# A fused six-layer attention kernel: the instruction order of four engines replaced, with reciprocal-root steps set between wide VectorE operations

## What was changed

No operation is taken out and none is added; the lists of the four compute engines are written in another order, and a few functions are cut in parts that can be placed apart: the mask matmul is its own function, the last feed-forward matmul goes by chunk, the pairs of 64-row copies and adds go one by one, and the softmax sum and its reciprocal are two calls. The nine root steps of half 0 are set one by one between other VectorE operations; of half 1, steps 0 and 1 are, and 2 to 8 stay together. `first_rows(1)` (the second sequence's transposed rows) moves ahead of the loops of TensorE and ScalarE. The stage offsets are renumbered from 5..8 and the like to 0..4. The diff is cut: the four loops are shown as they read after it, with a plus before the lines that moved or are new, and the lines taken out, which stand in the kernel before, are left out.

```diff
+            def mask(n):
+
+                wait(pe, W.centred, n)
+                mm(p_s[:], ident_b[:], wmask[:, n // CPU % TPB, :], start=True, stop=False, skip_group_check=True)
+
...
+            def ffn_out(u, c):
+
+                w = FCH[c]
+                if c == 0:
+                    wait(pe, W.v_out, turns["v"])
+                    wait(pe, W.x_next, 2 * turns["out"])
+                    turns["out"] += 1
+                wait(pe, gate_done[c], u + 1)
+                ins = mm(p_v[:, 0:TILE], w2[0:w, (u // NT) % 2, c, :], hid[0:w, c, :],
+                         start=(c == 0), stop=(c == len(FCH) - 1))
+                if c == len(FCH) - 1:
+                    ins.then_inc(W.w2_done, 1)
...
+            first_rows(1)
+            for i in range(UNITS + 4):
+                for u in at(i, 2):
                     probs_transposed(CPU * u)
+                for u in at(i, 4):
+                    ffn_out(u, 0)
+                for u in at(i, 1):
                     transposes(CPU * u, 1)
+                for u in at(i, 4):
+                    ffn_out(u, 1)
+                    ffn_out(u, 2)
+                for u in at(i, 1):
+                    mask(CPU * u)
+                for u in at(i, 3):
                     centred_rows(u)
+                for u in at(i, 2):
+                    attend(CPU * u)
+                for u in at(i, 1):
+                    transposes(CPU * u, 0)
                     project_high(CPU * u, 2)
+                for u in at(i, 0):
+                    project_high(CPU * u, 1)
+                    project_low(CPU * u, 1)
+                for u in at(i, 1):
                     project_low(CPU * u, 2)
+                for u in at(i, 0):
+                    project_high(CPU * u, 0)
+                    project_low(CPU * u, 0)
+                for u in last_units(i, 4):
+                    finish(u)
+                for u in at(i, 2):
+                    probs_transposed(CPU * u + 1)
+                for u in at(i, 1):
+                    scores(CPU * u)
+                for u in at(i, 3):
+                    rows_back(u)
+                for u in at(i, 1):
+                    transposes(CPU * u + 1, 1)
                     project_high(CPU * u + 1, 2)
                     project_low(CPU * u + 1, 2)
+                    transposes(CPU * u + 1, 0)
+                for u in at(i, 0):
+                    project_high(CPU * u + 1, 1)
+                for u in at(i, 3):
+                    hidden(u, 1)
+                    hidden(u, 0)
+                for u in at(i, 0):
+                    project_low(CPU * u + 1, 1)
+                for u in at(i, 1):
+                    mask(CPU * u + 1)
+                    scores(CPU * u + 1)
+                for u in at(i, 2):
                     attend(CPU * u + 1)
+                for u in at(i, 0):
                     project_high(CPU * u + 1, 0)
                     project_low(CPU * u + 1, 0)
+                for u in at(i, 2):
+                    out_projection(u, 0)
+                for u in at(i, 3):
+                    hidden(u, 2)
+                for u in at(i, 2):
                     out_projection(u, 1)
...
                 v.tensor_tensor(x_tok[:, k, :], x_tok[:, k, :], p_q[:, 128 * k:128 * k + 128], ALU.add
                                 ).then_inc(W.fin_add, 1)
+            for i in range(UNITS + 4):
+                for u in at(i, 1):
                     root(CPU * u, 5, 6)
+                for u in at(i, 4):
+                    gate(u, 0)
+                for u in at(i, 2):
+                    softmax_top(CPU * u + 1)
+                for u in at(i, 1):
                     root(CPU * u, 6, 7)
+                for u in at(i, 2):
                     softmax_centre(CPU * u + 1)
+                    softmax_total(CPU * u)
+                for u in at(i, 1):
+                    root(CPU * u, 7, 8)
+                for u in at(i, 2):
+                    softmax_inverse(CPU * u)
+                for u in at(i, 1):
+                    root(CPU * u, 8, ROOT)
+                    rotate_cos(CPU * u + 1, 1)
+                    rotate_sin(CPU * u + 1, 1)
+                for u in at(i, 2):
+                    softmax_total(CPU * u + 1)
+                for u in at(i, 1):
+                    norms(CPU * u + 1, 1)
+                for u in at(i, 4):
                     gate(u, 2)
+                for u in at(i, 3):
+                    add_attention(u, 0)
+                    add_attention(u, 1)
+                for u in at(i, 1):
+                    norms(CPU * u + 1, 0)
+                for u in at(i, 4):
+                    add_ffn(u, 1)
+                    add_ffn(u, 0)
+                for u in at(i, 1, 2):
+                    root(CPU * u + 1, 0, 1)
+                for u in at(i, 2):
+                    softmax_inverse(CPU * u + 1)
+                for u in at(i, 3):
+                    variance(u)
+                for u in at(i, 1):
                     rotate_cos(CPU * u + 1, 0)
+                for u in at(i, 0):
+                    split_later_rows(u)
+                for u in at(i, 1, 2):
+                    root(CPU * u + 1, 1, 2)
+                for u in at(i, 1):
                     rotate_sin(CPU * u + 1, 0)
+                for u in at(i, 1, 2):
+                    root(CPU * u + 1, 2, ROOT)
+                for u in at(i, 0):
+                    rotate_sin(CPU * u, 1)
+                    norms(CPU * u, 1)
+                    norms(CPU * u, 0)
+                for u in at(i, 3):
+                    normalise(u)
+                for u in last_units(i, 4):
+                    finish(u)
+                for u in at(i, 0):
+                    rotate_cos(CPU * u, 1)
+                    root(CPU * u, 0, 1)
+                for u in at(i, 1):
                     softmax_top(CPU * u)
+                for u in at(i, 0):
+                    root(CPU * u, 1, 2)
+                for u in at(i, 1):
                     softmax_centre(CPU * u)
+                for u in at(i, 0):
+                    root(CPU * u, 2, 3)
+                    rotate_cos(CPU * u, 0)
+                    root(CPU * u, 3, 4)
                     rotate_sin(CPU * u, 0)
+                    root(CPU * u, 4, 5)
+                for u in at(i, 3):
                     gate(u, 1)
...
+            first_rows(1)
+            for i in range(UNITS + 4):
+                for u in at(i, 1):
                     square(CPU * u + 1, 1)
+                for u in at(i, 3):
+                    outputs(CPU * u + 1)
+                for u in at(i, 2):
+                    exponents(CPU * u + 1)
+                for u in at(i, 4):
+                    gelu(u, 2)
+                for u in at(i, 1):
+                    square(CPU * u + 1, 0)
+                for u in at(i, 2):
+                    probs_out(CPU * u, 0)
+                    probs_out(CPU * u, 1)
+                    split_next_weights(u, 1)
+                for u in at(i, 1):
+                    halo(CPU * u)
+                for u in at(i, 3):
+                    ffn_squares(u)
+                for u in at(i, 1):
+                    keys(CPU * u)
+                for u in at(i, 0):
                     split_later_rows(u)
+                for u in at(i, 2):
+                    outputs(CPU * u)
+                for u in at(i, 1):
+                    queries(CPU * u, 1)
+                    queries(CPU * u, 0)
+                for u in at(i, 0):
+                    square(CPU * u, 1)
+                for u in at(i, 1):
                     values(CPU * u)
+                for u in at(i, 0):
+                    square(CPU * u, 0)
+                for u in at(i, 3):
+                    scaled_rows(u)
+                for u in at(i, 2):
+                    probs_out(CPU * u + 1, 1)
+                    probs_out(CPU * u + 1, 0)
+                for u in at(i, 1):
+                    split_next_weights(u, 0)
+                    halo(CPU * u + 1)
+                    keys(CPU * u + 1)
                     values(CPU * u + 1)
+                    queries(CPU * u + 1, 0)
+                    queries(CPU * u + 1, 1)
+                for u in at(i, 3):
+                    gelu(u, 1)
+                    gelu(u, 0)
+                for u in at(i, 1):
                     exponents(CPU * u)
...
                 if next_tables(u):
                     tables(u // NT + 1)
+            for i in range(UNITS + 2):
+                for u in at(i, 1):
                     norm(CPU * u, 0)
+                    add(CPU * u + 1, 1)
+                for u in at(i, 2):
+                    scale(CPU * u + 1)
+                for u in at(i, 1):
                     add(CPU * u + 1, 0)
+                    norm(CPU * u + 1, 1)
                     norm(CPU * u + 1, 0)
+                for u in at(i, 2):
+                    split_next_weights(u, 1)
+                for u in at(i, 1):
+                    split_next_weights(u, 0)
+                for u in at(i, 0):
```

(122 more changed lines are left out.)

111 lines of the change are left out of this document (1 added, 110 removed).

## The computation

```python
x = x + small_attention(_layernorm(x))              # causal, 16-wide q and k, values are x itself
x = x + _L0_ffn_ref(_layernorm(x), ...)             # six layers, DEPTH = 6:
    for i in range(DEPTH):
        x = attn_layer(shift_tokens(x), Wqkv[i], q_scale[i], k_scale[i], Wo[i]) + x
        x = ffn_layer(shift_tokens(x), ln_g[i], ln_b[i], W1[i], b1[i], W2[i], b2[i]) + x

def attn_layer(x, Wqkv, qs, ksc, Wo):               # x: 256 tokens x 128; 16 heads of 64
    qkv = x @ Wqkv
    q, k, v = jnp.split(qkv, 3, -1)
    q = l2norm(q) * qs
    k = l2norm(k) * ksc
    q = q * cos * scale + rotate_half(q) * sin * scale
    k = k * cos * inv + rotate_half(k) * sin * inv
    out = local_attention(q, k, v)                  # windows of 32, each sees itself and the one before
    return out @ Wo

def ffn_layer(x, g, bln, W1, b1, W2, b2):           # hidden width 341
    xn = (x - mu) / jnp.sqrt(var + 1e-05) * g + bln
    hg = xn @ W1 + b1
    a, gate = jnp.split(hg, 2, -1)
    return a * jax.nn.gelu(gate, approximate=False) @ W2 + b2
```

## Where the time went without the edit

| | before |
|---|---|
| measured time, median | 487.56 us |
| profiled execution, span of its slowest core | 485.4 us |
| TensorE busy (weight loads apart) | 448.8 us, 92% |
| VectorE busy | 432.7 us, 89% |
| ScalarE busy | 399.4 us, 82% |
| GpSimd busy | 327.5 us, 67% |
| spans of the eight cores | 482.9 to 485.4 us |
| mean granted TensorE clock of the cores | 0.983 to 0.989 |

### Its profile

How to read it: one execution, slowest core, us unless ns; L and a number is a source line. 1 busy time by engine, 2 the same in 40 slices (tenths; PEclk the granted TensorE clock), 3 DMA queues, 4 the chain that set the end, 5 groups by cost and what they waited for, 6 DMA issues and landing times.

```text
span 485.4 us, 14593 instructions; the slowest of 8 cores (482.9 to 485.4 us)
## 1 busy us (share of the span) xinstructions
PE 448.8 (92%) x5158; PEld 367.6 (76%) x5158; DVE 432.7 (89%) x1238; ACT 399.4 (82%) x775; POOL 327.5 (67%) x299
## 2 busy tenths in 40 slices
PE   9847779999999999999999999999999999999975
PEld 7735668788788778778788778778878877878873
DVE  3789999999999999999999999999999999999744
ACT  3626769989899889999989999989899888888851
POOL 5467786885886875877876867867868775576300
PEclk9989999999999999999999999999999999999988
DMA  6632100271100360100351100450110410110100
GB/s 179 171 100 77 45 18 19 61 215 33 46 18 18 84 194 29 48 18 18 108 172 28 47 22 13 127 168 14 46 34 2 131 35 1 46 34 3 51 7 12
DMA packets 20403, 30.21 MB, mean 62 GB/s; under 512 B 2158, under 2 KB 12396, under 8 KB 19692
## 3 DMA queue, kind: packets, MB, share of 16 engines
q1 hardware_dynamic: 19532, 27.70, 19.5%
q10 hardware_dynamic: 800, 1.57, 1.2%
HBM read 18.00 MB, written 0.26 MB: 38 GB/s over the span
## 4 chain that ended last, share of the span: by engine, by line
PE 32%; DVE 29%; POOL 17%; issue 13%; ACT 6%; DMA 1%; DVEq 1%; SPq 0%; POOLq 0%; ACTq 0%
POOL rotated L1149 10%; POOL rotated L1137 6%; PE bank L451 5%; PE bank L421 5%; PE bank L380 4%; DVE turned L710 4%; DVE ssq L715 4%; DVE rotated L698 3%; PE bank L402 3%; PE bank L381 3%; PE bank L387 3%; DVE total L768 3%; ACT squares L968 2%; PE bank L433 2%; DVE hid L795 2%
## 5 line engine op out<-in xcount | busy, mean ns | idle before, releaser
L1149 POOL TENSOR_TENSOR rotated<-rotated,root_y 128x512 f32<-128x512 f32 x96 | 99.3, 1045 | 105.5 <-DVE root_y L612 101.7
L1137 POOL TENSOR_TENSOR rotated<-rotated,turned 128x512 f32<-128x512 f32 x96 | 123.1, 1283 | 0.7 <-DVE rotated L698 0.2
L968 ACT ACTIVATE squares<-bank 128x512 f32<-128x512 f32 x96 | 56.7, 594 | 26.9 <-PE bank L387 26.8
L380 PE MATMUL bank<-w_lo,xs_hi 128*128 128x512 f32 x144 | 65.9, 457 | 6.5 <-DVE rotated L698 5.6
L402 PE MATMUL bank<-ident,rotated 128*128 128x128 f32 x384 | 59.4, 280 | 10.0 <-POOL rotated L1149 9.9
L698 DVE TENSOR_TENSOR rotated<-bank,tab 128x512 f32<-128x512 f32 x96 | 65.6, 683 | 1.4 <-ACT squares L968 0.5
L890 ACT ACTIVATE pt<-bank 64x512 f32<-64x512 f32 x96 | 56.9, 592 | 11.2 <-PE bank L433 8.9
L710 DVE TENSOR_TENSOR turned<-bank,tab 128x512 f32<-128x512 f32 x96 | 63.3, 680 | 1.0 <-issue 0.5
L715 DVE TENSOR_REDUCE ssq<-squares 128x8 f32<-128x512 f32 x96 | 62.9, 676 | 0.0
L402 PEld LDWEIGHTS bank<-ident,rotated 128*128 128x128 f32 x384 | 42.9, 141 | 25.8 <-POOL rotated L1149 22.8
L451 PEld LDWEIGHTS bank<-pt,vring 128*64 128x64 f32 x1536 | 51.0, 137 | 14.2 <-issue 11.8
(11 more groups left out here) (116 smaller groups left out, 876.0 us busy)
## 6 DMA issues: line engine op xcount, KB each, us to landing
vring<-vring SPq DMA_DIRECT2D x48, 192.0 KB, 2.5
raw<-in_wqkv SPq DMA_DIRECT2D x5, 1536.0 KB, 8.6
wo<-in_wo SPq DMA_DIRECT2D x6, 512.0 KB, 6.2
w<-in_w SPq DMA_DIRECT2D x6, 341.0 KB
raw<-in_wqkv ACTq DMA_DIRECT2D x2, 768.0 KB, 9.1
vring<-vring SPq DMA_DIRECT2D x24, 64.0 KB, 2.3
qks<-in_qks SPq DMA_DIRECT2D x6, 128.0 KB, 3.3
w<-in_w SPq DMA_DIRECT2D x6, 128.0 KB
```

Source lines behind the costliest of these rows:

```text
L380: mm(dst[:], xh, w_lo[:, buf, cols], start=True, stop=False)
L1137: gp.tensor_tensor(x, x, turned[:, n % 2, s, :], ALU.add).then_inc((W.add_q, W.add_k)[s], 1)
L1149: gp.tensor_tensor(x, x, root_y[:, n % 2, HPC * s:HPC * s + HPC].unsqueeze(2).to_broadcast([128, HPC, DH]), ALU.mult).then_inc((W.norm_q, ...
```

## Measured

Run time went up by 11.0%.

| | before | after |
|---|---|---|
| measured time, median | 487.5 us | 541.1 us |
| ratio to before, 95% interval | | 1.110 (1.108 to 1.112) |
| span of the slowest core | 485.4 us | 538.7 us |
| TensorE / VectorE busy on that core | 448.8 / 432.7 us | 496.1 / 497.1 us |
| ScalarE / GpSimd busy on that core | 399.4 / 327.5 us | 411.5 / 328.1 us |

The change made the kernel 11% slower. Of the 53 us, 42 lie between the first and the last scaling (1.79 us in each of 23.5 units) and 9.7 ahead of the first; the rest is behind the last. VectorE executes the same 1,238 instructions and is busy for 64 us more, so instructions of it must have become longer.

A forecast was written before the change was run, and what follows sets the result against it. The prediction took VectorE's list as the bound, TensorE close behind and binding afterwards. 24 units at 0.6 us saved and a 1.5 us later start gave 487.6 - 14.4 + 1.5 = 474.7 us; predicted 475, 80% between 465 and 487 us.

The forecast's parts named there:

- VectorE's list as the bound of the kernel: Steady part before the change: VectorE busy 63.4 of 67 us, its longest listed wait a fraction of a microsecond in fifteen units.
- a root step with an independent operation behind it at 0.09 us instead of 0.19: VectorE's root chain: interleaving eight steps of half 0, two of half 1 and the reciprocals saves 1.2 us a unit.
- the price of the moved steps: VectorE's interleaved root steps: about 0.8 us saved on eight of half 0, 0.2 on two of half 1.
- TensorE as the new bound: Steady units: TensorE, covered 17.5 us a unit, holds the new period at 17.25 us, 0.6 less, with waits handed round.
- the start: Before unit 0: both engines now wait for the second sequence's norm, adding about 1.5 us.
- strongest way to the slow side: TensorE's new list meets norms and copies later, losing 0.5 us more a unit: 500 us; slower by over 2%: 0.10.

## Review

### Why the prediction was wrong

The main cause: VectorE's small steps of the reciprocal root (16 or 17 columns, all operands in SBUF) are held while GpSimd executes an instruction that reads SBUF, and the new order sets them beside GpSimd's 1.0 and 1.3 us instructions. With GpSimd's adds, norms and scalings left out, fills of about equal length (1.33 and 1.10 us) that read nothing in their place, and nothing else touched, the changed kernel took 485.4 instead of 541.1 us; the same replacement in the kernel before moved it from 487.5 to 489.9. In the changed kernel's trace each of the 112 root steps that overlap a GpSimd operation took 0.41 us or more, and none of the other 338 more than 0.18 us.

The Trainium skill, page "SBUF — State Buffer", section "Who interferes with whom", says that VectorE and GpSimd share one pair of SBUF ports: a VectorE instruction with two SBUF inputs contends with a GpSimd instruction that reads SBUF and not with one that only writes, while one in a two-port mode contends with GpSimd without that exception, and whichever comes first has the pair to its end. The runs agree: beside the fills a two-input root step fell from 720 to 170 ns on average, while a one-source step with nothing but fills beside it took 461 ns, and 167 when it got a second SBUF input. That it is here VectorE that waits, with GpSimd's add at 1.28 us before and after, agrees too; in which mode a one-source step runs no row shows.

Point by point:

- The forecast took VectorE's list as the bound of the kernel. Right, before and after. VectorE was covered 95% and then 98% of a steady window and waited for nobody.
- It took a root step with an independent operation behind it at 0.09 us instead of 0.19, so that 1.2 us of VectorE's time would go in each unit and its period become 16.7 us. The gain is there when the holds are taken out, though its size is not measured alone. (The 0.19 is an average; steps that wait for one another start 0.21 us apart.) With GpSimd writing only and all root steps in the two-input form, the new order ran at 16.74 us a unit and took 468.4 us; the old order with the same fills took 489.9 us at 17.88 us a unit, but with its first two root steps in the one-source form. By the means of these steps there (294, 250 and 221 ns against about 165 unheld) up to 10 of the 21 us can be due to the form, an estimate; that leaves 11 us or more for the order.
- The step that failed is the price of the moved steps. I took 0.09 us from a place where GpSimd was idle, and used it at places where GpSimd runs; the sum had no term for what GpSimd does beside them. In the changed kernel the second root step behind the product that releases GpSimd's add took 1.12 us at one place and 1.28 us at another. Four groups of root steps and the split of the state, which also has two SBUF inputs, grew together from 37.5 to 123.6 us, 3.6 us a unit, against the 1.2 us saved; the period rose from 17.77 to 19.56 us.
- The profile before had held the warning. GpSimd waited 64.4 us in fifteen units for the end of the root chain. The forecast used that row to show that GpSimd is not the bound; it also meant that GpSimd stood still while the chain ran, which is why eight steps took only 0.17 us each. GpSimd's timeline before has the gap, from 261.92 to 264.51 us, around the chain that ran from 262.81 to 264.43:

```profile
260.64 1.28 POOL L1137 TENSOR_TENSOR rotated<-rotated,turned 128x512 f32<-128x512 f32 x1
264.51 1.04 POOL L1149 TENSOR_TENSOR rotated<-rotated,root_y 128x512 f32<-128x512 f32 x1 [2.59 <-DVE root_y L612]
```

- Adding one reading GpSimd instruction of 1.04 us ahead of the norms of half 1, where GpSimd idles while that half's chain runs, made the kernel before 14.3 us slower.
- It took TensorE as the new bound, at 17.25 us a unit. Not borne out: the new order freed of most holds (fills, all root steps with two inputs) ran at 16.74 us, below that, with VectorE still at 98% of its windows. In that run TensorE was covered for 64.5 of 67 us, 16.1 us a unit, against 17.5 in the kernel before for the same matmuls: so part of the 17.5 was matmuls drawn out and no need of TensorE's.
- It put the start at 1.5 us. Too small: VectorE's first rotary product came at 30.1 instead of 28.3 us, and GpSimd's first scaling at 54.8 instead of 45.1 us, 9.7 us later. With fills and two-input root steps it came at 50.4, so about 4.4 of these went with the holds and 5.3 stayed with the new order.
- Its strongest way to the slow side was TensorE meeting norms and copies late, for 500 us. The time did end on the slow side, but by another road. Late norms and copies are not what made it slow, since fills of the same length at the same places in the order took 55.7 us away.
- The lower TensorE clock on one die (medians 0.850 and 0.967) is no cause: the dies' spans were 538.4 and 537.6 us, and the same kernel with the clock at 0.962 to 0.973 on every core took 540.5 and 540.7 us.

Placing the chain of the first half whole where GpSimd idles gave back only 12.4 us (528.7 us). VectorE's idle time rose by 0.7 us a unit there, likely because the softmax sum behind the chain came later: TensorE's weight loads waited 38.0 us for its scaling instead of 14.1. No run tells this wait from others. What order would keep both the interleaving and the real GpSimd work was not tried.

### What to carry to other kernels

Before a small VectorE operation with its operands in SBUF is moved, look at what GpSimd executes at the new place: its price there is the rest of GpSimd's instruction (here up to 1.28 us for 16 or 17 columns), not its own 0.17 us. An idle gap of GpSimd may be protecting a chain on VectorE, so a wait for that chain is not time free to fill. When an engine's busy time grows with the same instructions, compare the means by form and set the long ones beside the other engine's timeline; a hold is not listed as a wait.

### What the hardware showed that was not expected

- A hold between VectorE and GpSimd is booked as duration: the same two-input operation on 16 columns was 0.16 us or 1.12 us long, and VectorE's idle time beside it was 0.2 us in 52 cases.
- A GpSimd fill, which reads nothing, holds a one-source VectorE step from SBUF to SBUF with 17 columns (mean 461 ns, 167 with a second SBUF input) and leaves two-input ones alone (170 ns). Where a reading instruction and a fill followed one another, a one-source step of 16 columns was held through both and took about 2.0 us.
- Steps that wait for the one before start 0.21 us apart, and with an independent operation behind them they gave way after 0.07 to 0.09 us; this part of the forecast held.
